# A Mamba and SwiGLU block: softplus as one activation, its TensorE sum replaced, and the batches written out

**Profile.** The page is one execution under the profiler, slowest core; times in us unless marked ns, Lnnn a source line. Parts: engine busy times, 40 slices in busy tenths (PEclk is TensorE's granted clock), DMA queues, the critical chain, the costliest instruction groups (busy, mean ns, idle before and its releaser), DMA issues.

```text
span 542.9 us, 6815 instructions
## 1 busy us (share of the span) xinstructions
PE 489.6 (90%) x2003; PEld 247.6 (46%) x2003; DVE 490.0 (90%) x552; ACT 392.3 (72%) x639; POOL 423.4 (78%) x219
## 2 busy tenths in 40 slices
PE   8978987999999999999999998899999997748885
PEld 7434442634454436434554435434454534313463
DVE  5867699989999899999999999789999999999963
ACT  3567896599767985799578984699767985653531
POOL 8659697988879887898789886878869887898510
PEclk9989998999999999999999999799999999758999
DMA  8061507600651025500670045300651025500000
GB/s 217 24 155 19 138 2 162 148 0 1 153 131 48 0 60 125 148 1 1 156 167 8 0 99 134 99 0 0 149 127 52 0 56 126 147 1 1 1 19 19
DMA packets 27390, 39.27 MB, mean 72 GB/s; under 512 B 3832, under 2 KB 10072, under 8 KB 27360
## 3 DMA queue, kind: packets, MB, share of 16 engines
q1 hardware_dynamic: 25168, 38.38, 29.8%
q10 hardware_dynamic: 2192, 0.55, 0.5%
HBM read 3.27 MB, written 2.10 MB: 10 GB/s over the span
## 4 chain that ended last, share of the span: by engine, by line
PE 45%; ACT 21%; DVE 17%; issue 15%; ACTq 0%; POOL 0%; POOLq 0%; DVEq 0%
DVE state L1223 13%; PE dense_ps L548 11%; ACT decay_ps L753 6%; PE y_ps L522 5%; PE dense_ps L599 4%; PE c_ps L506 3%; PE dense_ps L550 3%; PE y_ps L520 3%; PE dense_ps L573 2%; PE dense_ps L582 2%; DVE state L1233 2%; ACT L849 2%; PE dense_ps L530 2%; ACT L753 2%; ACT x L759 1%
## 5 line engine op out<-in xcount | busy, mean ns | idle before, releaser
L1042 POOL TENSOR_TENSOR prod<-du_rep,b_rep 128x2048 f32<-128x2048 f32 x63 | 286.3, 4545 | 58.2 <-DVE state L1223 33.9
L1223 DVE TENSOR_TENSOR_SCAN state<-decay_ps,prod 128x512 f32<-128x512 f32 x256 | 298.5, 1205 | 24.0 <-ACT decay_ps L753 22.8
L753 ACT ACTIVATE decay_ps<-delta_rep,a_neg 128x512 f32<-128x512 f32 x252 | 168.6, 690 | 37.7 <-DVE state L1223 37.5
L1233 DVE TENSOR_TENSOR state<-state,c_ps 128x1536 f32<-128x1536 f32 (+1 forms) x63 | 122.7, 1948 | 5.6 <-ACT c_rep L796 2.5
L530 PE MATMUL dense_ps<-x_all,ident 128*128 128x256 f32 x316 | 81.0, 399 | 1.6 <-ACT x_t L846 1.6
L530 PEld LDWEIGHTS dense_ps<-x_all,ident 128*128 128x128 f32 x316 | 60.2, 198 | 31.4 <-issue 14.0
L522 PE MATMUL y_ps<-state,gather 128*32 128x512 f32 x504 | 72.1, 646 | 0.0
L548 PE MATMUL dense_ps<-h_t,tap_t 128*128 128x512 f32 x128 | 59.7, 609 | 2.5 <-ACT h_t L811 2.5
L1067 POOL TENSOR_TENSOR state<-state,c_rep 128x512 f32<-128x512 f32 x40 | 51.3, 1283 | 2.2 <-ACT c_rep L796 2.2
L506 PE MATMUL c_ps<-bc,pick 64*128 64x512 f32 x64 | 32.7, 511 | 12.9 <-DVE state L1233 12.9
L548 PEld LDWEIGHTS dense_ps<-h_t,tap_t 128*128 128x128 f32 x128 | 23.5, 192 | 38.3 <-issue 35.8
(11 more groups left out here) (205 smaller groups left out, 699.8 us busy)
## 6 DMA issues: line engine op xcount, KB each, us to landing
du_rep<-z_wm SPq DMA_DIRECT2D x64, 256.0 KB, 5.0
delta_rep<-z_ln SPq DMA_DIRECT2D x64, 256.0 KB, 4.5
out_dram<-y_out SPq DMA_DIRECT2D x7, 256.0 KB, 2.4
state<-L_attn_in_proj_w_in ACTq DMA_DIRECT2D x1, 256.0 KB, 4.1
x_all<-L_attn_x_in SPq DMA_DIRECT2D x1, 256.0 KB, 4.4
state<-L_ffn_w_gate_in SPq DMA_DIRECT2D x1, 192.0 KB, 10.2
state<-L_ffn_w_up_in SPq DMA_DIRECT2D x1, 192.0 KB, 3.5
state<-L_ffn_w_down_in SPq DMA_DIRECT2D x1, 192.0 KB, 4.4
```

The lines of the kernel that those rows point to most:

```text
L753: A(decay_ps[n % DECAYS][:, :], decay_ps[n % DECAYS][:, :] if spread_first else delta_rep[:, h, c, :], ACT.Exp, scale=a_neg[:, col:col + 1 ...
L1042: TT(prod[quad % 2][:, :, :], du_rep[:, h, :, :], b, ALU.mult).then_inc(prod_ready, 1)
L1223: dve.tensor_tensor_scan(state[n // BLOCKS % 2][:, n % BLOCKS, :], decay_ps[n % DECAYS][:, :], prod[n // BLOCKS % 2][:, n % BLOCKS, :], 0. ...
L1233: TT(state[quad % 2][:, mine, :], state[quad % 2][:, mine, :], c_ps[:, :].unsqueeze(1).broadcast_to([P, BLOCKS - mine.start, T]), ALU.mult ...
```

**Timings so far.**

- time, median of 3 runs: 545.51 us (545.23 to 546.42)
- span of the profiled execution: 542.9 us
- PE busy: 489.6 us (90%)
- DVE busy: 490.0 us (90%)
- ACT busy: 392.3 us (72%)
- POOL busy: 423.4 us (78%)
- one scan (L1223) x256: 1205 ns
- one decay (L753) x252: 690 ns
- one weighing of the states (L1233) x63: 1948 ns
- z_abs (L778), z_pos (L779), each x14: 689 ns, 690 ns
- z_e (L832), z_abs (L836), z_wm (L840), z_ln (L849), each x7: 1074, 1068, 1063, 1058 ns
- z_ln taken from PSUM (L791) x14: 594 ns
- one table load of ScalarE: 1283 ns
- eight stirs ahead of gate0, at 244.01 us: 3.72 us
- C (L506), skip (L520), gather (L522) of the quad at 255 us: 0.49, 1.13, 1.06 us
- first z_abs, first table load for a decay, first scan: at 24.14, 29.63 and 31.68 us

**Task.**

```python
# x: (8, 512, 128) f32; 256 inner channels, 16 states, 4 taps, rank 64; hidden size 384
h = x * rsqrt(mean(x * x) + 1e-05) * norm_w
xs, res = split(h @ in_proj_w.T)
u = silu(causal_conv(xs, conv_w) + conv_b)
delta, Bm, Cm = split(u @ x_proj_w.T)
delta = softplus(delta @ dt_proj_w.T + dt_proj_b)
# for each of the 512 steps, with A = -exp(A_log):
state = exp(delta * A) * state + (delta * u) * Bm
y = sum_over_states(state * Cm)
y = (y + u * D) * silu(res)
x = layernorm(x + (y @ out_proj_w.T + x))
x = layernorm(x + ((silu(x @ wg.T) * (x @ wu.T)) @ wd.T))   # weights: int32 / 127
```

**Patch.** Each half of delta is one Softplus of ScalarE, from the bank of z to SBUF with the bias in it, both at step 14. The activations, VectorE's and GpSimd's sums of the start, and TensorE's jobs d0 and d1 are gone. In `PLAN`, eight stirs of up0 stand in quad 5 in place of d0, d1 and one stir. The loop over the middle batches is written out. SyncE waits for the half of z where it waited for d.

```diff
                 ["Fgate0", "Fgate0", "Fgate0", "Fgate0", "Fgate0", "Fgate0", "Fgate0", "gate0", "C", "gate1", "S"],
-                ["d0", "C", "S", "gate2", "d1", "Fup0", "up0"],
+                ["Fup0", "Fup0", "Fup0", "Fup0", "C", "S", "gate2", "Fup0", "Fup0", "Fup0", "Fup0", "up0"],
                 ["up1", "b0", "up2", "S", "C", "b1", "down"],
                 ["Fb2", "Fb2", "b2", "C", "b3", "S"]]
         BANK = {"h": 0, "xs0": 1, "proj": 0, "xs1": 0, "res0": 2, "res1": 1, "xd": 1, "z0": 2, "z1": 0, "x1": 1,
                 "gate0": 1, "up0": 2, "gate1": 2, "up1": 0, "gate2": 1, "up2": 2, "b0": 1, "b1": 1, "down": 0,
-                "b2": 2, "b3": 1, "d0": 0, "d1": 0}
-        ACT_AT = {"hx": 0, "y": 3, "h": 0, "r1": 5, "silu": 9, "xd": 12, "x1n": 12, "z": (13, 14), "x1": 13,
-                  "ze": 14, "zw": 16, "zwm": 17, "ln": 19, "gate": (19, 19, 22), "b": (25, 28, 31, 31), "down": 28,
-                  "d": (21, 23), "c": 2}
+                "b2": 2, "b3": 1}
+        ACT_AT = {"hx": 0, "y": 3, "h": 0, "r1": 5, "silu": 9, "xd": 12, "x1n": 12, "z": 14, "x1": 13, "gate": (19, 19, 22), "b": (25, 28, 31, 31), "down": 28,
+                  "c": 2}
...
-                if self.k0 < 0:
-                    eng.wait_ge(delta_ready, h + 1)
-                else:
-                    self.wait_taken(eng, f"d{h}")
+                self.wait_taken(eng, f"z{h}")
...
-            for k in (-1, 0, 1, 2):
-                iteration(Iteration(k))
-            with eng.Fori(0, (B - 4) // 2) as i:
-                for k in (3, 4):
-                    iteration(Iteration(k, 2 * i))
-            for k in (B - 1, B):
+            for k in range(-1, B + 1):
...
-                elif kind == "d":
-
-                    it.wait(pe, z_step, 4, 1, 3)
-                    mm(ps[:, :], ident[:, :], z_e[:, n, :], start=True, stop=False)
-                    it.wait(pe, wm_ready, 1, 1, 1)
-                    mm(ps[:, :], ident[:, :], z_wm[:, n, :], start=False, stop=False)
-                    it.wait_taken(pe, f"z{n}")
-                    mm(ps[:, :], ident[:, :], z_pos[:, n, :], start=False, stop=False)
-                    it.wait(pe, ln_ready, 1, 1, 1)
-                    last = mm(ps[:, :], ident[:, :], z_ln[:, n, :], start=False, stop=True)
...
-            def z_parts(it, h):
-                name = f"z{h}"
-                it.wait_full(act, name)
-                A(z_abs[:, h, :], it.ps(name)[:, :], ACT.Abs, bias=dtb[:, h:h + 1]).then_inc(z_step, 1)
-                it.take(A(z_pos[:, h, :], it.ps(name)[:, :], ACT.Relu, bias=dtb[:, h:h + 1]), name)
+            def soften(it, h):
+
+                if it.k0 > -1:
+                    it.wait(act, du_ready, HALVES, 0, h + 1)
+                    for c in range(BLOCKS):
+                        it.wait(act, delta_in[h][c], 16, 0, 16)
+                it.wait_full(act, f"z{h}")
+                it.take(A(delta[:, h, :], it.ps(f"z{h}")[:, :], ACT.Softplus, bias=dtb[:, h:h + 1]), f"z{h}")
...
-            def take_delta(it, h):
-                name = f"d{h}"
-                it.wait_full(act, name)
-                it.take(A(delta[:, h, :], it.ps(name)[:, :], ACT.Copy), name)
...
-                    for h in range(HALVES):
-                        if step == at["z"][h]:
-                            if h == 0 and it.k0 == 0:
-                                it.wait(act, delta_ready, HALVES, 0, HALVES)
-                            z_parts(it, h)
-                    if step == at["ze"]:
-                        it.wait(act, z_step, 4, 1, 2)
-                        A(z_e[:, :, :], z_abs[:, :, :], ACT.Exp, scale=-1.0
-                          ).then_inc(z_step, 1)
-                    if step == at["zw"]:
-                        it.wait(act, z_step, 4, 1, 3)
-                        A(z_w[:, :, :], z_e[:, :, :], ACT.Copy, bias=1.0).then_inc(z_step, 1)
-                    if step == at["zwm"]:
-                        it.wait(act, prod_ready, QUADS, 0, CHUNKS + 1)
-                        it.wait(act, z_step, 4, 1, 4)
-                        A(z_wm[:, :, :], z_w[:, :, :], ACT.Copy, scale=-1.0, bias=1.0).then_inc(wm_ready, 1)
+                    if step == at["z"]:
+                        for h in range(HALVES):
+                            soften(it, h)
...
-                if it.ins and step == at["ln"]:
-                    it.wait(act, z_step, 4, 1, 3)
-                    A(z_ln[:, :, :], z_e[:, :, :], ACT.Ln, bias=1.0).then_inc(ln_ready, 1)
-                if it.ins:
-                    for h in range(HALVES):
-                        if step == at["d"][h]:
-                            take_delta(it, h)
...
-                A(a_neg[:, 0:1], cw[:, 0, 0:1], ACT.Exp)
+                A(a_exp[:, 0:1], cw[:, 0, 0:1], ACT.Softplus)
                 take_xd(it)
-                it.wait_full(act, "z0")
-                A(z_abs[:, 0, :], it.ps("z0")[:, :], ACT.Abs, bias=dtb[:, 0:1]).then_inc(z_step, 1)
-                act.wait_ge(z_step, 1)
-                A(z_e[:, 0, :], z_abs[:, 0, :], ACT.Exp, scale=-1.0).then_inc(z_step, 1)
+                for h in range(HALVES):
+                    soften(it, h)
                 act.wait_ge(wt_turned, 5)
                 A(a_exp[:, :], y_ps[:, 0:CHUNKS * HALVES * BLOCKS], ACT.Exp).then_inc(a_exped, 1)
-                act.wait_ge(z_step, 2)
-                A(z_ln[:, 0, :], z_e[:, 0, :], ACT.Ln, bias=1.0).then_inc(ln0_ready, 1)
                 act.wait_ge(a_ready, 1)
...
-            def soften_first(it):
-                relu_z(it, 0)
-                dve.wait_ge(z_step, 2)
-                TS(z_wm[:, 0, :], z_e[:, 0, :], 1.0, -1.0, ALU.add, ALU.add).then_inc(head_step, 1)
-                dve.wait_ge(head_step, 1)
-                TT(z_wm[:, 0, :], z_e[:, 0, :], z_wm[:, 0, :], ALU.subtract).then_inc(soft_step, 1)
+            def first_du(it):
+                it.wait_delta(dve, 0)
+                TT(du[:, 0, :], delta[:, 0, :], u[0][:, 0, :], ALU.mult).then_inc(du_ready, 1)
                 dve.wait_ge(a_exped, 1)
                 TS(a_neg[:, :], a_exp[:, :], -1.0, None, ALU.mult).then_inc(a_ready, 1)
-                dve.wait_ge(soft_step, 1)
-                TT(z_wm[:, 0, :], z_wm[:, 0, :], z_pos[:, 0, :], ALU.add).then_inc(soft_step, 1)
-                dve.wait_ge(soft_step, 2)
-                dve.wait_ge(ln0_ready, 1)
-                it.wait_taken(dve, "z0")
-                TT(delta[:, 0, :], z_ln[:, 0, :], z_wm[:, 0, :], ALU.add).then_inc(delta_ready, 1)
-                dve.wait_ge(delta_ready, 1)
-                TT(du[:, 0, :], delta[:, 0, :], u[0][:, 0, :], ALU.mult).then_inc(du_ready, 1)
                 it.wait_full(dve, "b0")
                 it.take(dve.tensor_copy(b_rep[0][:, 0, :], it.ps("b0")[:, :]), "b0")
```

More of the change, by code:

```diff
@@ L97, in mamba_swiglu_postln @@
         h_t = sb("h_t", [M, TAPS - 1 + T])
-        z_abs, z_pos, z_e, z_wm, z_ln = [sb(f"z_{n}", [P, HALVES, T]) for n in ("abs", "pos", "e", "wm", "ln")]
-        z_w, delta, du = z_abs, z_ln, z_wm
+        delta = sb("delta", [P, HALVES, T])
+        du = sb("du", [P, HALVES, T])
         xd = sb("xd", [P, T])
@@ L198, in mamba_swiglu_postln @@
         low_ready = sem("low_ready")
[L199 to L202, removed]
         last_weighed = sem("last_weighed")
@@ L219, in mamba_swiglu_postln @@
         last_out = sem("last_out")
-        head_step = sem("head_step")
         spread_set = sem("spread_set")
@@ L224, in mamba_swiglu_postln @@
         third_ready = sem("third_ready")
-        soft_step = sem("soft_step")
-        delta_ready = sem("delta_ready")
         du_ready = sem("du_ready")
@@ L417, in iteration @@
                 if it.ins and it.k0 > -1:
-                    summed_up = value(it.job_count("d0")[1])
+                    softened = value(it.job_count("z0")[1])
                     used = value(it.count(GROUPS, 0, GROUPS))
@@ L433, in iteration @@
                             replicate(du_rep, du, 0, c, du_in)
[L434 to L437, removed]
+                    if it.k0 > -1:
+                        sp.wait_ge(taken[it.bank("z0")], softened)
                     for c in range(BLOCKS):
@@ L444, in iteration @@
                     if it.k0 == -1:
-                        sp.wait_ge(delta_ready, 2)
+                        it.wait_delta(sp, 1)
                     else:
@@ L699, in iteration @@
                             pe.wait_ge(spread_made, 1)
-                            pe.wait_ge(delta_ready, 1)
+                            it.wait_delta(pe, 0)
                             spread_delta(0)
@@ L964, in iteration @@
                         head_it = Iteration(-1)
-                        if n == 0:
-                            second_half(head_it)
                         if n == 1:
@@ L972, in iteration @@
                     dense(it, n)
-                    if it.k0 == 0 and n == 2:
-                        second_log()
             run(act, iteration)
@@ L1042, in multiply @@
```

(12 more changed lines are left out.)

**After the run.** Change in run time: +7.0%.

The changed kernel takes 582.97 us (582.6 to 584.37, 4 runs) against 545.37 us (543.78 to 546.42, 4 runs): 1.070 times as long, 95% interval 1.067 to 1.072. The profiled span went from 542.9 to 581.5 us.

The account below looks back on a forecast made before the run. VectorE was taken to bound the kernel, busy in nearly all of a 61 us batch. Seven times 7.4 us (52), less 5 at the start, less 8 of decay waits: plus 39, 584 us; predicted 581, between 563 and 595.

Parts of the forecast that it names:

- The stall: Quad 5, seven batches: stirs wait for gate1's product; scan 24 starts 8 us after it, not 2.8; 5.2 us lost each.
- The clock halves the stirs and C: TensorE, idle before the stirs, gets clock 0.50 for about 5 us: stirs and C double, 2.2 us more per batch.
- The start gains 5 us: At the kernel's start two table loads and the sum in front of the first decay go: about 5 us in all.
- The waits for decays give back 1.3 us a batch, 8 us in all: With ScalarE relieved, VectorE's few waits for decays at most come back: 1.3 us a batch, six times, 8 us.
- ScalarE's table switches stay four a batch: On ScalarE, per batch: 8.2 us of activations and copies go, two softplus add 1.4 us, table switches stay four.

**Why the prediction was right in its cause and its total, and what it missed.**

The main cause is the place of four stirs in TensorE's order, not the softplus. A stir is a matmul that only keeps TensorE busy, and TensorE takes its jobs in the order of the plan. A stir of up0 needs a bank of PSUM that gate1 holds until VectorE has multiplied it, after scan 22 of the batch. The change put four of them in front of C, the sums and gate2, on which VectorE's next weighing and, through ScalarE, its next decay hang. With the same stirs sent to a bank that was already free, nothing else changed, the kernel took 531.7 us instead of 583.0. With those four stirs and three of the four behind gate2 taken out, softplus and the written-out batches kept, it took 538.4. And with softplus in parts and the loop as in the kernel before, moving its single stir of up0 to that place took it from 544.9 to 601.1 us.

A period is the time from gate1's product in one batch to that in the next.

- *The stall, forecast at 5.2 us a batch from durations of the kernel before plus 2.2 for the clock, in seven batches: 52 us.* This held, in size and mechanism. The six periods grew by 43.3 us over those of a kernel before without its loop (38.0 measured, and 5.3 of the loop's turn that the change took away), and the stretch behind the seventh product by 6.6: 50 us. With 18 more stirs in a free bank, which keep TensorE busy through the wait and leave only the wait, a period was 64.9 us against 59.84 without it: 5.1 us. The next scan then began 7.9 us after gate1's product, where the prediction had 8 and the kernel before 2.8. In that sum two terms were off and cancelled: the four stirs took 1.99 us and not 1.7, ScalarE's tanh and copies 1.5 and not 1.9. In whole kernels the wait is 37.6 us (531.7 to 569.3) and the clock 13.7 (569.3 to 583.0), where the prediction had 36 and 15.
- *The clock halves the stirs and C.* Held for the stirs, and for C in four batches of seven: after 9.0 us idle the four stirs took 3.41 us in one batch, and 3.41 to 3.78 in all seven, against 1.99 in the run that kept TensorE busy. C behind them took 0.73 to 0.79 us in four batches and 0.49, at full clock again, in three. In the first five periods the clock added 1.4 to 2.8 us, least where C and skip behind the stirs ran at full clock and most where skip ran at half too (1.86 us for 1.12). The Trainium skill, "TensorE: Matmul & The Clock Gate", section "Part 1: The HAM clock gate", says that the array is throttled by default and that activity releases the throttle; the trace agrees in the batch that ends its idle stretch at 268.6 us, with 0.50 granted after it and 1.00 again from 272 us on. At the start of the same trace it doesn't agree: 0.50 was granted from 26 to 28 us, with TensorE busy before and during it.
- *The start gains 5 us.* It gained 6.0 at the first product of gate1, but not where and not how the prediction had it, by two table loads and the sum in front of the first decay. One load fewer stood there (two from 20 us on, where there had been three), and the first scan began at 31.88 us, and had at 31.68. Delta was there 3.3 us sooner, but the four stirs ahead of its spread took 3.68 us at a clock that had dropped (0.72 from 24 to 28 us), where they had taken 1.99, and the spread began at 29.16 instead of 28.45. That the clock took this gain is shown by the three runs with the same start in which it stayed at 1.00 there: the stirs took 1.99 us and the first scan began at 29.95 or 29.96, 1.7 us earlier than before. The rest of the gain came behind the first scan, where Abs, Exp, Ln and two table loads of the second half had stood among the decays.
- *The waits for decays give back 1.3 us a batch, 8 us in all.* This step failed in its mechanism. Its 1.3 us is also half of what its own rows allow at most: 13.7 us of waits in 326 us are 2.5 us in a batch of 60. The relief of ScalarE gave next to nothing in a batch: with the four stirs in a free bank the period is 59.84 us with softplus in one activation, and it was 59.83 to 59.96 with all its parts. From 100 to 400 us VectorE waited 8.6 us for decays there, and 9.5 in the kernel before with its batches written out. What was given back lay in one place, the turn of the loop: 65.1 us there against 59.8 elsewhere, and 60.0 in the first five periods once the kernel before was written out (541.4 us against 545.2). The prediction had not read the loop at all; its share of 5.3 us came close to the 8 by chance.
- *ScalarE's table switches stay four a batch.* Held: 28 in seven batches. A load stands ahead of the two softplus activations and one ahead of the next decays, each 1283 ns, as ahead of Ln and the tanh before. The timeline of the changed kernel:

```profile
252.40 1.28 ACT L754 ACT_TABLE_LOAD   x1
...
253.69 1.26 ACT L754 ACTIVATE delta<-dense_ps,dtb 128x512 f32<-128x512 f32 x2
...
254.97 1.28 ACT L725 ACT_TABLE_LOAD   x1
```

The Trainium skill, "ScalarE: Activation LUTs", section "What ACT_TABLE_LOAD costs", gives 1283 ns for the load and 1380 ns for a drain with it, 2.66 us for each switch. The trace agrees with the load, but shows no such drain: the decay before it ended at 252.38, and softplus began at 253.69, 1.3 us later. The measurement decides.

What softplus in one activation is worth by itself is seen between two runs that both have no loop, no stall and one stir of up0: 538.4 us with it, 541.4 us with its parts, 3.0 us. At the first product of gate1 it is 6.6 us ahead; the six periods then lose 3.1 us, with the next scan up to 1.1 us later behind gate1's product: d0 and d1 no longer fill TensorE's time, the granted clock is 0.921 over the span against 0.966, and C and skip ahead of gate2 run at half clock in most batches. With eight stirs in place of the one, the first four in a free bank, the periods are as short as before (59.84 us), and the kernel takes 531.7 us. So 9.8 us is what softplus and stirs are worth together.

**What to carry to other kernels.**

A filler that keeps an engine warm is still an instruction in an in-order queue: what it waits for, all behind it waits for; here four of them in front of the work that counts made 531.7 us into 583.0. Give it a buffer that has long been free, or put it behind the work that others wait for, and read from the trace when its buffer comes free, not only how long it runs. And before counting on the relief of an engine, look whether the one that sets the period waits for it; here 45 us less work on ScalarE shortened no batch by more than 0.2 us.

**What the runs showed of the hardware that was not expected.**

- A turn of the loop cost 5.3 us in one period out of six, in a kernel whose batches take 59.8 us: ScalarE stood 2.72 us with nothing to wait for, TensorE's clock fell meanwhile (0.69 from 336 to 344 us), and both passed it on. The Trainium skill, "Runtime: NRT & Kernel Launch", section "Instruction fetch mechanics", says that a taken branch to a target outside the fetched window stalls until it is fetched. Whether a fetch was the cause of the 2.72 us is not shown; that the loop was, the written-out kernel shows.
- After 4.80 us idle the granted clock stood at 0.50 from 276 to 284 us: C took 0.79 us instead of 0.49, skip 2.07 instead of 1.13 and gather 1.94 instead of 1.06. This is from the kernel before with its one stir moved ahead of C.
- The same start gave two times. In the profiled execution of the changed kernel the granted clock fell from 1.00 to 0.50 just before 26 us, though TensorE had been busy in 1.90 to 2.00 of every 2 us from 16 us on; in three runs that differ from it only in TensorE's jobs of quad 5 it stayed at 1.00, and the first scan came 1.9 us earlier. What made it fall was not found. The stretch in the changed kernel: us, busy us of PE, PEld, DVE, ACT, POOL; PEclk; DMA share; GB/s.

```profile
26.00:28.00 2.00, 2.00 (x6) 1.56 (x6) 0.55 (x2) 1.40 (x2) 2.00 (x1) 0.50 0.43 55
```

In these four kernels the first product of gate1 ended between 131.6 and 134.1 us, last in the changed kernel. Of the 2.5 us between it and the one with the stirs in a free bank 1.9 lie before the first scan; the differences behind the first scan are not explained.
